# Last step of a gated scan with its gate in halves, its y added ahead, and the last stores cut by columns

### What is the reference?

```python
xn = layernorm(x)                                  # x: (4, 2048, 512) f32
z = sigmoid(einsum('btd,ed->bte', xn, Wz) + bz)
h_tilde = einsum('btd,ed->bte', xn, Wh) + bh
h_t = (1 - z + 1e-8)_t * h_(t-1) + (z * h_tilde)_t  # along t, h_0 = 0, by a doubling scan
y = bf16(xn) / s_in, kernel / s_k -> e4m3fn; dot in f32; * (s_in * s_k); bf16; + bias
out = x + h + y
```

### Which lines change?

In the last step (63) pz, z and 1 - z are made in halves as ph was. Its py is projected ahead of the ph of step 62; ScalarE makes its biased y and widens it to f32, VectorE transposes it into out_sb and GpSimd adds x to it, all outside the last step's code. ScalarE also makes z scaled by unscale, and the scan starts from h scaled in the same way, so the scan's result comes out scaled; it is transposed into hy and added to out_sb, the first half by GpSimd, the second by VectorE. The store of the last group is cut: 64 of each 128 columns (slices 0 and 1) are stored for all tokens once step 61's add of x is done, the other 64 at the end in two halves of the tokens, two stores of each half by SyncE and two by ScalarE.

```diff
@@ -250,6 +259,10 @@
 
         HALVES = [slice(0, TT // 2), slice(TT // 2, TT)]
         LAST = STEPS - 1
+
+        def y_place(k):
+
+            return 2 * LAST - 1 - k if k >= LAST - 1 else k
 
         def x_tile(t):
             return x[:, t // TT % X_SLOTS, t % TT]
@@ -309,14 +322,18 @@
         def w_rows(w, quad):
             return (wz_in, wh_in)[w].rearrange("(i b e) d -> i e b d", i=QUADS, b=EB)[quad]
 
+        def half_tokens(half):
+            return slice(HALVES[half].start * P, HALVES[half].stop * P)
+
         def half_blocks(half):
             return slice(HALVES[half].start * P // BLOCK, HALVES[half].stop * P // BLOCK)
 
-        def store_last(eng, half, quads):
-            blocks = half_blocks(half)
+        EARLY = EB // 2 * BLOCK
+
+        def store_last(eng, blocks, cut, quads):
             for quad in quads:
-                eng.dma_start(quad_rows(out, G - 1, quad, blocks),
-                              out_of(G - 1)[quad_parts(quad), blocks]).then_inc(last_stored, 16)
+                eng.dma_start(quad_rows(out, G - 1, quad, blocks)[:, :, cut],
+                              out_of(G - 1)[quad_parts(quad), blocks, cut]).then_inc(last_stored, 16)
 
         block = ctx.enter_context(nc.Block())
 
@@ -423,14 +440,16 @@
                         load_again(g)
                 if s % EB == 0 and s // EB + 3 < G:
                     load_group(s // EB + 3)
-            sp.wait_ge(out_ready, LAST)
-            sp.wait_ge(out_half_ready[0], 1)
-            store_last(sp, 0, range(QUADS))
-            sp.wait_ge(out_half_ready[1], 1)
-            store_last(sp, 1, range(QUADS // 2))
+
+            sp.wait_ge(out_ready, LAST - 1)
+            store_last(sp, slice(0, BLOCKS), slice(0, EARLY), range(QUADS))
+            sp.wait_ge(out_ready, LAST + 1)
+            for half in range(len(HALVES)):
+                sp.wait_ge(out_half_ready[half], 1)
+                store_last(sp, half_blocks(half), slice(EARLY, P), range(QUADS // 2))
             sp.wait_ge(stored[0], 16 * QUADS * (G // 2))
             sp.wait_ge(stored[1], 16 * QUADS * (G // 2 - 1))
-            sp.wait_ge(last_stored, 16 * QUADS * len(HALVES))
+            sp.wait_ge(last_stored, 16 * QUADS * (1 + len(HALVES)))
 
         @block.gpsimd
         def _(pool):
@@ -504,7 +523,7 @@
                 g, eb = k // EB, k % EB
                 if eb == 0:
                     wait_again(pool, g)
-                pool.wait_ge(turned_back, k + 1)
+                pool.wait_ge(turned_back, y_place(k) + 1)
                 nc.gpsimd.tensor_tensor(columns(eb, out_of(g)), columns(eb, out_of(g)), columns(eb, again_of(g)),
                                         ALU.add).then_inc(out_ready, 1)
 
@@ -512,6 +531,12 @@
                 pool.wait_ge(one_minus_z_ready, s + 1)
                 nc.gpsimd.tensor_scalar(a[:, s % GATE_SLOTS], a[:, s % GATE_SLOTS], 1.0, A_EPS,
                                         ALU.mult, ALU.add).then_inc(a_ready, 1)
+
+            def gate_half(s, half):
+                tokens = half_tokens(half)
+                pool.wait_ge(one_minus_z_half_ready, half + 1)
+                nc.gpsimd.tensor_scalar(a[:, s % GATE_SLOTS, tokens], a[:, s % GATE_SLOTS, tokens], 1.0, A_EPS,
+                                        ALU.mult, ALU.add).then_inc(a_half_ready, 1)
 
             def tile(t):
                 scales_of(t)
@@ -541,7 +566,7 @@
             normalise(8)
             normalise(9)
             gate(2)
-            for s in range(EB - 1, STEPS):
+            for s in range(EB - 1, LAST):
                 gate(s)
                 for k in backs(s - 1):
                     add_x(k)
@@ -549,13 +574,15 @@
                     cast_kernel(KERNEL_ROUND[s - 1])
                 for t in stats_at(s):
                     tile(t)
-                if s == LAST:
-                    for k in backs(s)[:-1]:
-                        add_x(k)
-                    blocks = half_blocks(0)
-                    pool.wait_ge(half_turned_back, 1)
-                    nc.gpsimd.tensor_tensor(columns(s % EB, out_of(G - 1), blocks), columns(s % EB, out_of(G - 1), blocks),
-                                            columns(s % EB, again_of(G - 1), blocks), ALU.add).then_inc(out_half_ready[0], 1)
+            add_x(LAST)
+            gate_half(LAST, 0)
+            add_x(LAST - 1)
+            gate_half(LAST, 1)
+            blocks = half_blocks(0)
+            pool.wait_ge(out_ready, LAST)
+            pool.wait_ge(half_turned_back, 1)
+            nc.gpsimd.tensor_tensor(columns(EB - 1, out_of(G - 1), blocks), columns(EB - 1, out_of(G - 1), blocks),
+                                    in_blocks(hy[:, 0])[:, blocks], ALU.add).then_inc(out_half_ready[0], 1)
 
         @block.scalar
         def _(act):
@@ -625,11 +652,11 @@
                                      scale=s_inverse[:, 1:2]).then_inc(kv_ready, 1)
 
             def scale_y(k):
-                act.wait_ge(py_done, k + 1)
+                act.wait_ge(py_done, y_place(k) + 1)
                 nc.scalar.activation(y_bf[:, k % 2], flat(py[:, k % 2]), ACT.Copy, scale=s_product[:]).then_inc(y_ready, 1)
 
             def bias_y(k):
-                act.wait_ge(y_ready, k + 1)
+                act.wait_ge(y_ready, y_place(k) + 1)
                 if k >= 2:
                     act.wait_ge(hy_ready, k - 1)
                 nc.scalar.activation(y_biased[:, k % 2], y_bf[:, k % 2], ACT.Identity,
@@ -648,6 +675,25 @@
                     act.wait_ge(h_ready, s - GATE_SLOTS + 1)
                 nc.scalar.activation(a[:, s % GATE_SLOTS], z[:, s % GATE_SLOTS], ACT.Identity, scale=-1.0,
                                      bias=1.0).then_inc(one_minus_z_ready, 1)
+
+            def widen_y(k):
+
+                act.wait_ge(y_biased_ready, y_place(k) + 1)
+                act.wait_ge(turned_back, k - 1)
+                nc.scalar.activation(hy[:, k % 2], y_biased[:, k % 2], ACT.Copy).then_inc(y_wide_ready, 1)
+
+            def gate_half(s, half):
+                tokens = half_tokens(half)
+                act.wait_ge(pz_half_done, half + 1)
+                act.wait_ge(b_ready, s - GATE_SLOTS + 2)
+                nc.scalar.activation(z[:, s % GATE_SLOTS, tokens], flat(pz[:, (s + half) % 2, HALVES[half]]), ACT.Sigmoid,
+                                     scale=unscale[:, 0, s % EB:s % EB + 1], bias=cols[:, s % EB:s % EB + 1]).then_inc(z_half_ready, 1)
+                act.wait_ge(z_half_ready, half + 1)
+                act.wait_ge(h_ready, s - GATE_SLOTS + 1)
+                nc.scalar.activation(a[:, s % GATE_SLOTS, tokens], z[:, s % GATE_SLOTS, tokens], ACT.Identity, scale=-1.0,
+                                     bias=1.0).then_inc(one_minus_z_half_ready, 1)
+                nc.scalar.activation(z[:, (s + 1) % GATE_SLOTS, tokens], z[:, s % GATE_SLOTS, tokens], ACT.Copy,
+                                     scale=unscale[:, 1, s % EB:s % EB + 1]).then_inc(z_scaled_ready, 1)
 
             sum_rows(0, 0)
             sum_rows(1, 0)
@@ -697,12 +743,19 @@
                 for t in round_at(s):
                     to_f8(t)
                     cast_q(t)
+                if s == LAST - 1:
+                    scale_y(LAST)
+                    bias_y(LAST)
+                    widen_y(LAST)
                 for k in backs(s):
                     scale_y(k)
                     bias_y(k)
-            act.wait_ge(out_ready, LAST)
-            act.wait_ge(out_half_ready[1], 1)
-            store_last(act, 1, range(QUADS // 2, QUADS))
+            gate_half(LAST, 0)
+            gate_half(LAST, 1)
+            act.wait_ge(out_ready, LAST + 1)
+            for half in range(len(HALVES)):
+                act.wait_ge(out_half_ready[half], 1)
+                store_last(act, half_blocks(half), slice(EARLY, P), range(QUADS // 2, QUADS))
 
         @block.vector
         def _(dve):
@@ -849,7 +902,7 @@
 
             def add_y(k):
                 dve.wait_ge(h_ready, k + 1)
-                dve.wait_ge(y_biased_ready, k + 1)
+                dve.wait_ge(y_biased_ready, y_place(k) + 1)
                 v.scalar_tensor_tensor(hy[:, k % 2], h_of(k), unscale[:, 1, k % EB:k % EB + 1],
                                        y_biased[:, k % 2], ALU.mult, ALU.add).then_inc(hy_ready, 1)
 
@@ -862,33 +915,36 @@
                 dve.wait_ge(hy_ready, k + 1)
                 v.transpose(columns(eb, out_of(g)), in_blocks(hy[:, k % 2])).then_inc(turned_back, 1)
 
+            def start_last(s):
+                eb = s % EB
+                v.tensor_scalar(h_start[:], scan_from(s), unscale[:, 1, eb:eb + 1], None, ALU.mult).then_inc(h_start_ready, 1)
+
+            def turn_back_y(k):
+                dve.wait_ge(y_wide_ready, 1)
+                v.transpose(columns(k % EB, out_of(k // EB)), in_blocks(hy[:, k % 2])).then_inc(turned_back, 1)
+
             def last_step(s):
                 g, eb = s // EB, s % EB
-                dve.wait_ge(z_ready, s + 1)
-                dve.wait_ge(a_ready, s + 1)
```

(59 more changed lines are left out.)

### What did one profiled run look like?

How to read it: one execution, slowest core, us unless ns; L and a number is a source line. 1 busy time by engine, 2 the same in 40 slices (tenths; PEclk the granted TensorE clock), 3 DMA queues, 4 the chain that set the end, 5 groups by cost and what they waited for, 6 DMA issues and landing times.

```text
span 411.4 us, 6590 instructions
## 1 busy us (share of the span) xinstructions
PE 400.0 (97%) x1950; PEld 190.2 (46%) x1950; DVE 338.8 (82%) x510; ACT 332.9 (81%) x544; POOL 262.5 (64%) x396
## 2 busy tenths in 40 slices
PE   8989999999999999999999999999999999999991
PEld 7744444444444444444444444444444444444441
DVE  5878899998878878888787887788878889998664
ACT  4987877887788788788778899988897899998561
POOL 5675687687766666576566666667656658555532
PEclk9999999999999999999999999999999999999998
DMA  7885337849997989999898999997989999998744
GB/s 233 223 263 154 72 56 200 164 136 197 202 245 140 242 154 206 191 200 223 161 243 146 207 241 213 229 208 188 199 208 197 260 158 207 249 192 175 153 102 102
DMA packets 174260, 77.54 MB, mean 188 GB/s; under 512 B 98956, under 2 KB 165004, under 8 KB 174220
## 3 DMA queue, kind: packets, MB, share of 16 engines
q1 hardware_dynamic: 173388, 76.44, 88.5%
q10 hardware_dynamic: 832, 0.66, 0.6%
HBM read 36.18 MB, written 16.78 MB: 129 GB/s over the span
## 4 chain that ended last, share of the span: by engine, by line
PE 90%; SPq 3%; POOL 2%; DVE 1%; issue 1%; DMA 1%; ACT 0%; DVEq 0%; POOLq 0%
PE py L1028 13%; PE pz L1016 13%; PE pz L1011 13%; PE ph L1011 13%; PE ph L1010 13%; PE pz L1010 13%; PE ph L1016 13%; SPq L331 2%; DMA w_natural<-in_L_attn_Wh_dram 1%; SPq L327 1%; POOL w_natural L493 1%; POOL a L513 0%; DVE h_first L877 0%; POOL n_lo L488 0%; DVE hy L882 0%
## 5 line engine op out<-in xcount | busy, mean ns | idle before, releaser
L513 POOL TENSOR_SCALAR a<-a 128x512 f32<-128x512 f32 x64 | 42.7, 667 | 90.7 <-ACT a L649 84.6
L1011 PE MATMUL ph<-x_hi,w_lo 128*128 128x512 f16 (+1 forms) x256 | 95.8, 376 | 0.0
L1010 PE MATMUL ph<-x_hi,w_hi 128*128 128x512 f16 (+1 forms) x256 | 95.8, 376 | 0.0
L1010 PE MATMUL pz<-x_hi,w_hi 128*128 128x512 f16 x252 | 95.5, 379 | 0.0
L1011 PE MATMUL pz<-x_hi,w_lo 128*128 128x512 f16 x252 | 95.5, 379 | 0.0
L508 POOL TENSOR_TENSOR out_sb<-out_sb,x_again 128x512 f32<-128x512 f32 x56 | 86.6, 1551 | 13.5 <-DMA x_again<-in_L_attn_x_dram 7.5
L644 ACT ACTIVATE z<-pz,cols,unscale 128x512 f32<-128x512 f32 x64 | 49.6, 775 | 48.2 <-PE pz L1016 48.2
L792 DVE TENSOR_TENSOR n_lo<-xn,n_hi 128x512 f16<-128x512 f32 x58 | 43.2, 747 | 33.1 <-ACT n_hi L584 33.1
L1016 PE MATMUL ph<-x_lo,w_hi 128*128 128x512 f16 (+1 forms) x264 | 66.1, 373 | 0.0
L1016 PE MATMUL pz<-x_lo,w_hi 128*128 128x512 f16 (+1 forms) x260 | 65.9, 376 | 0.0
L1028 PE MATMUL py<-x_q,kq 128*128 128x512 bf16 x256 | 64.1, 379 | 0.0
(11 more groups left out here) (99 smaller groups left out, 518.5 us busy)
## 6 DMA issues: line engine op xcount, KB each, us to landing
x_ring<-in_L_attn_x_dram SPq DMA_DIRECT2D x14, 1024.0 KB, 8.3
x_again<-in_L_attn_x_dram SPq DMA_DIRECT2D x56, 256.0 KB, 5.3
out_dram<-out_sb SPq DMA_DIRECT2D x56, 256.0 KB, 4.9
x_ring<-in_L_attn_x_dram SPq DMA_DIRECT2D x16, 256.0 KB, 4.3
out_dram<-x_ring SPq DMA_DIRECT2D x4, 256.0 KB, 4.1
out_dram<-out_sb SPq DMA_DIRECT2D x6, 128.0 KB, 2.5
w_natural<-in_L_attn_Wz_dram SPq DMA_DIRECT2D x4, 128.0 KB, 3.3
w_natural<-in_L_attn_Wh_dram SPq DMA_DIRECT2D x4, 128.0 KB, 3.8
```

What stands on the lines that cost most here:

```text
L1010: pe.matmul(dst, w_hi[:, w, kb, cut], x_hi[:, slot, tiles, kb], start=(kb == 0), stop=False)
L1011: pe.matmul(dst, w_lo[:, w, kb, cut], x_hi[:, slot, tiles, kb], start=False, stop=False)
```

### How long did it take before?

| what | value |
|---|---|
| time, median of 3 runs | 412.57 us (412.42 to 412.88) |
| profiled execution's own time | 413.24 us |
| its span | 411.4 us |
| TensorE (PE) busy | 400.0 us, 97% |
| VectorE (DVE) busy | 338.8 us, 82% |
| ScalarE (ACT) busy | 332.9 us, 81% |
| GpSimd (POOL) busy | 262.5 us, 64% |
| one 128x256 scan on VectorE (L877) | 0.75 us |
| one 128x256 product (L873), mean | 0.474 us |
| one 128x256 transpose (L885), mean | 0.446 us |
| SyncE's wait for the first half of the output (L427) | 10.5 us |
| SyncE's last wait, for the stores to land (L433) | 2.9 us |
| last group's stores by SyncE (128 KB), issue to landing, median | 2.5 us |
| last group's stores by ScalarE (128 KB), issue to landing, median | 3.2 us |
| DMA share of 396.7 to 403.0 us | 0.06 |

### What did the forecast say?

TensorE was taken to bound the kernel up to its last step, then VectorE, then the stores. Issue, 1.1 us, and emptier engines, up to 0.7, were expected to take nearly 1.6 us off 412.57: 410.95 us, range 410.3 to 411.9.

### Did it help?

Run time went down by 0.54%.

| | before | changed |
|---|---|---|
| time, median | 412.73 us (6 runs) | 410.33 us (6 runs, 410.2 to 410.6) |
| ratio to before, 95% interval | 1 | 0.9946 (0.9936 to 0.9956) |
| profiled execution's own time and span | 413.24, 411.4 us | 410.58, 408.8 us |
| start of step 61's scan (VectorE) | 390.07 us | 389.50 us |
| from there to the end of the span, "the tail" | 21.33 us | 19.30 us |

By the medians the kernel got 2.4 us faster. In the two traces the span is 2.6 us shorter, but 0.57 us of that is already there at the first scan (26.51 against 25.94 us), in instructions that the change leaves as they are, and it is still 0.57 us at the scan of step 61. So the two traces are compared by the tail: it is 2.03 us shorter.

The account below looks back on a forecast made before the run.

Parts of the forecast that it names:

- the two terms of the sum: End of the kernel: 1.1 us for the last store's issue and up to 0.7 us for the emptier DMA engines.
- TensorE's end stays where it is: Last ph on TensorE: same columns in another order, so its halves still end near 401.7 and 403.0 us.
- Two additions of y leave VectorE's chain, 1.04 us: VectorE's last step: 0.50 us each with 0.02 us of issue go; final add ends at 405.7 instead of 406.7.
- GpSimd's second half of a has 0.7 us to spare: Last step on GpSimd: second half of a, due at 403.3 us behind step 62's add, has 0.7 us to spare.
- The last store issued 1.1 us sooner: Last stores, four on each queue: the last issue should end near 406.9 us instead of 408.0, 1.1 us sooner.
- The transfers, priced by packet or by bytes, up to 0.7 us more: Late transfers: by packet 5 us, ending 0.5 us sooner; by bytes 2.5 us, emptier engines giving up to 0.7 us.
- Slower by 256-byte rows that still block the engines: Last stores: costly early rows still in the engines, end at 413.6 us; chance of slower by over 0.2% 0.03.

### Why was the prediction right, and where its sum was off?

The main cause of the measured gain is the new way to store the last group: half of its columns leave early, and the rest is shared evenly between SyncE's and ScalarE's queues. The packets of the last stores then ran for 2.8 us instead of 4.9. With the new stores alone, on the old last step, the kernel's time fell by 0.32% of itself (ratio 0.9968), 1.3 us, and the tail, from the scan of step 61 (two steps before the last) to the end, from 21.33 to 19.89 us, 1.44 of the 2.03 us that the whole change took off it. The new last step, with its shorter chain on VectorE, then brought another 0.59 us of tail. With the new last step alone and the stores of before, the kernel was not faster but slower by 0.5 us in the median (ratio 1.0011, interval 1.0001 to 1.0020).

Point by point:

- Faster, to 410.95 us, between 410.3 and 411.9: measured 410.33, faster, at the very edge of the range. The forecast gain was 1.6 us, the measured one 2.4 by the medians. The direction was right and so were the two terms of the sum, but both terms were too small, and it took little for the time to fall outside the range.
- TensorE's end stays where it is: so it was, the last matmul of ph ended 12.94 us after step 61's scan for 12.91.
- Two additions of y leave VectorE's chain, 1.04 us: the mechanism was right and the size close. From the first product to the final add the chain took 3.98 us instead of 4.89, 0.91 less. The missing 0.13 us lies between product and scan (0.59 us for 0.52, and 0.56 for 0.50), where the scan now has one wait more, for its half of a.
- GpSimd's second half of a has 0.7 us to spare: it had about 0.1. It was due 13.2 us after step 61's scan and came at 13.85, and the scan that reads it started at 14.03. GpSimd's add of x for the last step, which stands ahead of both halves, took 1.68 us, where the last add of this size in the kernel before took 1.27. GpSimd's add for the first half of the output stands behind the second half of a, so the first store left only 0.15 us sooner, and the packets started 0.2 us sooner, not the 0.6 us or so that the prediction had.
- What the shorter chain is worth: the prediction added it up with the stores as one way to the end, and in the changed kernel that way was real. What it didn't say is that the chain's gain hangs on the stores. The same new step made the tail 0.38 us longer with six stores of whole columns on SyncE's queue and two on ScalarE's, 0.25 us shorter (20.59 for 20.84) with whole columns shared four and four, and 0.59 us shorter with half the columns gone as well. With the old step and the new stores the DMA engines ran dry for 0.3 us between the two halves, and in the changed kernel, with the second half sooner, they didn't; with whole columns they were busy throughout, so a sooner second half had no gap to fill.
- In the slower case the second half came 0.9 us sooner, ScalarE issued its two stores at 15.80 us after the scan instead of 16.72, in the middle of SyncE's first four, and SyncE's last two issues stalled: six issues took 4.53 us instead of 3.07. Holding ScalarE's two back by 0.76 us, with an added instruction of 0.72 us, took SyncE's issues back to 3.11 us and the tail from 21.71 to 21.35 us. Of the time, the ratio fell from 1.0011 to 0.9996, with intervals that just overlap, so the gain in time is not sure. That ScalarE's early issue brings the stall is shown by one trace on each side; how it does so is open, as SyncE's fifth issue was overdue at 406.67 us and ScalarE's first packet moved at 406.94.
- The last store issued 1.1 us sooner: this term was too small. Counted from the scan it ended 1.31 us sooner (16.65 for 17.96): 0.92 from the chain and 0.39 from the issues behind it. ScalarE's four issues took 1.91 us in all with 64 KB each, and 2.35 with 128 KB and everything else the same.
- The transfers, priced by packet or by bytes, up to 0.7 us more, of which the total took 0.5: this term was too small as well. From the end of the last issue to the end of the span it is 2.65 us for 3.4 before, 0.7 us less. The late packets needed 2.8 us, near the 2.5 of the price by bytes and far from the 5 of the price by packet. The changed kernel with whole columns, otherwise the same, ended 1.29 us later (tail 20.59 us), of which its last issue explains 0.43, and the engines were busy until about 409.3 us: that the tail also waited for transfers is shown.
- These two terms are the tail by their definition, the last issue and what comes after it, so their 2.0 us is the 2.03 us of the tail and no second proof of it. The ratio's interval, 0.9936 to 0.9956, is 1.8 to 2.6 us and holds both the 2.03 us and the 2.4 us of the medians. The start of the kernel alone, which the change leaves as it is, moved its first scan between 25.45 and 26.51 us in the traces. It stays open whether anything more than that spread is behind the difference.
- Slower by 256-byte rows that still block the engines: this didn't come about. The early stores, issued from 397.66 us on, had left the engines before the late ones came; the DMA engines stood idle from 401.8 to 405.0 us.

The Trainium skill, "DMA: Bandwidth & Descriptors", section "Specifications", puts the least transfer for full rate at 512 B and says that below it the engine reads, modifies and writes. The traces agree in part: with the late stores shared four and four, a byte in rows of 256 B cost about 30% more than in rows of 512 B (40.6 ns for two packets of 256 B, 31.0 ns for one of 512 B). That the engine reads and modifies is seen in no run here. But a short packet still cost 0.66 of a long one, and moving half of them to where the engines were idle paid for that.

The same page of the Trainium skill, section "Issuing engines are not separate DMA queues", says that issuing from several engines saves only the time of the issue, since all run on the same 16 DMA engines. Here that isn't the whole of it. With nothing changed in the kernel before but the share of its 1.05 MB, four stores on each queue instead of six and two, the last issue ended 0.38 us sooner and the tail was 0.49 us shorter; but the packets also ran 4.2 us instead of 4.9 and took 31.0 ns each for 33.8, though the engines were busy throughout in both (shares of 0.98 and 1.06). So some time of the transfers themselves was saved too, in one trace of each.

### What carries over to other kernels?

At the end of a kernel, look at the stores before the arithmetic: a chain 0.9 us shorter in front of whole-column stores was worth 0.25 us of tail at best here, and cost 0.38 us when the queues were shared six and two. Store early whatever is final while the engines are idle, even in rows half as long, and share the last stores so that both queues start and end together. Look whether the DMA engines run dry between the last stores: the shorter chain paid most here where they did. When two traces are compared, count from an event just ahead of the change; 0.57 us of the difference lay ahead of everything that was changed.

### What did the runs show of the hardware that was not expected?

- Issuing a store can block: with six stores of 128 KB on SyncE's queue and ScalarE's two issued at the same time as its third and fourth, the last two issues took 1.25 and 1.34 us instead of 0.47 and 0.67; with 64 KB stores in the same order six issues took 3.15 us, with no stall. What limits the queue was not measured.
- With that stall, a pair of stores issued 0.76 us later came with a tail 0.36 us shorter (one trace each).
- With the DMA engines about full, one queue of 512-byte rows moved 170 GB/s in one stretch (share 0.94) and 297 GB/s in another (share 1.08): the busy share doesn't say how close to their rate the engines are, and a single stretch is not the rate of a queue.
- The scan behind two waits started 0.06 to 0.07 us later than behind one, although what the new wait was for was ready; the final add, also behind two waits, showed nothing of the kind.
